# Attention with the relative product in two row tiles, and one PSUM bank for the odd jobs

## The chip, the cores and the metric

The kernel runs on one core of a Trainium2 chip. The metric is the device time of one execution in microseconds (us), a median over several runs. One execution was also recorded by the hardware profiler; its rows are what is quoted below. The engines are PE (TensorE; its weight loads have a row of their own, PEld), DVE (VectorE), ACT (ScalarE), POOL (GpSimd) and SP (SyncE, which here only issues transfers).

## The reference

A layer of three parts on 16 sequences of 512 tokens with 128 channels: a mixture-of-experts feed-forward, an attention with relative positions, and the same feed-forward again. The change is in the attention:

```python
q, k, v = proj(Wq, bq), proj(Wk, bk), proj(Wv, bv)          # 16 heads of 8
dist = clip(arange(s)[:, None] - arange(s)[None, :], -128, 128) + 128
rel_pos = rel_emb[dist]
scores = einsum('bhqd,bhkd->bhqk', q, k) + einsum('bhqd,qkd->bhqk', q, rel_pos)
attn = softmax(scores / sqrt(8))
local_ctx = einsum('bhqk,bhkd->bhqd', attn, v)
sigma_q = elu(q) + 1
global_attn = einsum('bhqk,hkv->bhqv', sigma_q, M) / (einsum('bhqk,hk->bhq', sigma_q, z) + 1e-6)[..., None]
out = (gate * local_ctx + (1 - gate) * global_attn) @ Wo.T + bo
```

## The kernel before

The two feed-forward parts are left as they are. The attention works through 16 sequences. A sequence has 8 items: four sets of four heads, times two halves of 256 queries. An item `c` has four quarters `k`, so that the attention is a stream of 512 quarters; each engine's order is written out by hand in its own `slot(c)`. Items run as a pipeline: in slot `c` PE makes the band product of item `c + 4`, the scores of item `c + 2` (for the maxima alone), the turned scores and exponents of item `c`, and the values of items `c - 1` and `c`. Besides these there are odd jobs, placed by a table of (item of the sequence, quarter): those of the coming sequence (`project`: turn the normalised input, project queries, keys and values) and those of the leaving one (`leave`: turn the attention outputs, the global attention, turn the mixed result, project it). A place is written (item of the sequence, quarter), as (0, 3).

One quarter on PE, in this order:

- `scores_turned` (L956): for two heads, two products of 256 columns each into `ps_t`. Each head sits in its own 32 rows of the array, which holds q and k in three parts of 8 rows. The row that carries the maxima comes by a transfer through `m_in`. A head's product waits until the exponent of the quarter before has read its half of `ps_t` (`exp_done`).
- `scores` (L984): one product of 512 columns for each of the other two heads, in the other two groups of rows, into `ps_s`.
- `add_turned` (L969): 8 (in two quarters of every eight, 2) transposes of 128 columns over the whole array that add the relative part `rel` to `ps_t`.
- `band_product` (L994): one product over all 128 rows, q times a table `rs` that holds the relative table for two heads side by side, zero in the rows of other heads; 512 columns into the one bank of `ps_r`.
- an odd job, if there is one (L1023 to L1084), into the bank `misc_p` (maxima and the coming sequence) or `misc_e` (the leaving one).
- `values` (L1009): eight column-tiled products into `ps_v`.

ACT runs, in a quarter, two exponents of `ps_t` (L1121), the copy of `ps_r` out of PSUM (L1130), then copies for odd jobs (L1139 the turned input `xT`, L1148 the keys `k32`). POOL sends the copied band to DRAM; SP reads it back with one column less per row, which makes it the relative part `rel` for item `c`. DVE takes the maxima of `ps_s + rel` (L1315), copies the turned maxima (L1325), and reads the odd jobs' results. SP issues, in order, the transfers of `rel`, of the maxima (L1262) and, in items 2 to 4 of a sequence, the 24 pieces of the coming sequence's queries and keys (L1270). The first band product of a sequence waits for all 12 query pieces (`q_in`).

## Time and profile before

| | |
|---|---|
| time, median of 3 runs | 2710.12 us (2702.3 to 2720.28) |
| the profiled execution's own time | 2691.08 us |
| its span, from the first instruction to the last | 2687.9 us |
| mean granted clock of TensorE | 0.884 |
| busy: PE, DVE, ACT, POOL | 78%, 56%, 52%, 42% |

The times before are those of whole executions; the span is what the rows below are measured in, from its start. The attention's stream of quarters stands at about 705 to 2068 us. Rows of PE give the start of a group of like instructions and the time to the end of its last one. Matmuls overlap, so a group's own length says less than the distance from its start to the next group's.

### The profile page before, as it was taken

To read this page: it belongs to the slowest core of one execution; us is meant where nothing else is said; L and a number is where in the kernel's file an instruction comes from. 1 tells how busy PE (TensorE), PEld (TensorE's weight loads), DVE (VectorE), ACT (ScalarE), POOL (GpSimd) and SP (SyncE) were. 2 spreads that over 40 slices of the span, in tenths; PEclk is the share of its full clock that TensorE was granted. 3 is DMA by queue.
4 is the path that set the end of the run, shared out by engine and by line. 5 is a ranking of instruction groups with operands and counts; after the bars stand their busy time and mean duration, and the time that the engine had idled before them with its cause. 6 is when DMAs were issued, how large, how long until landed. Compare 5 with 4: busy or idle time off the path is not lost. (4 is left out here: it accounts for less than half of the span.)

```text
span 2687.9 us, 48245 instructions
## 1 busy us (share of the span) xinstructions
PE 2106.8 (78%) x15592; PEld 1458.7 (54%) x15592; DVE 1515.0 (56%) x4196; ACT 1390.9 (52%) x2765; POOL 1132.6 (42%) x1600
## 2 busy tenths in 40 slices
PE   5565896721799999999999999999998656699660
PEld 3454675610456666666655666666665545477440
DVE  7564564532456666666756666666664656455341
ACT  3444564410466666666655656666664444466340
POOL 1665003466344443444434443445431256300556
PEclk9777998865699999999999999999999777899885
DMA  5244886632788878878888877878882114487662
GB/s 138 97 142 151 244 235 193 195 86 40 203 235 230 225 226 229 234 223 217 230 224 218 224 216 216 234 217 229 228 234 80 35 41 139 136 248 235 192 192 76
DMA packets 382766, 496.50 MB, mean 185 GB/s; under 512 B 43956, under 2 KB 316212, under 8 KB 382516
## 3 DMA queue, kind: packets, MB, share of 16 engines
q1 hardware_dynamic: 326964, 308.74, 43.8%
q0 software_dynamic: 53248, 184.07, 21.0%
q8 instruction: 126, 2.06, 0.3%
q14 instruction: 124, 1.02, 0.1%
q10 hardware_dynamic: 2304, 0.61, 0.1%
HBM read 252.56 MB, written 214.95 MB: 174 GB/s over the span
## 5 line engine op out<-in xcount | busy, mean ns | idle before, releaser
L1315 DVE CUSTOM_DVE_ANT_0 at_junk<-at_ps_s,at_rel 128x512 bf16<-128x512 f32 x1024 | 666.3, 688 | 400.8 <-PE at_ps_s L984 383.7
L1121 ACT ACTIVATE at_probs<-at_ps_t 128x512 f32<-128x512 f32 x1024 | 558.4, 595 | 499.7 <-PE at_ps_t L969 499.3
L969 PE MATMUL at_ps_t<-tab_ident,at_rel 128*128 128x128 f32 x3328 | 496.8, 290 | 0.0
L517 POOL DMA_INDIRECT ffn_zg<-rows_z,rows_home x256 | 249.3, 974 | 473.1 <-issue 398.4
L969 PEld LDWEIGHTS at_ps_t<-tab_ident,at_rel 128*128 128x128 f32 x3328 | 372.5, 146 | 82.2 <-issue 22.9
L507 POOL DMA_INDIRECT rows_x<-ffn_xe,rows_index x256 | 253.6, 990 | 258.9 <-ACT ffn_xe L459 181.9
L718 DVE TENSOR_TENSOR ffn_h<-ffn_silu,ffn_ps_gate 128x512 f32<-128x512 f32 x248 | 170.4, 687 | 329.3 <-ACT ffn_silu L480 250.4
L480 ACT ACTIVATE ffn_silu<-ffn_ps_mid 128x512 f32<-128x512 f32 x248 | 149.0, 601 | 396.1 <-PE ffn_ps_gate L319 234.9
L956 PE MATMUL at_ps_t<-at_qs,at_ks 25*128 25x256 f32 x2048 | 300.4, 335 | 58.5 <-DMA at_qs<-at_mrow 58.3
L956 PEld LDWEIGHTS at_ps_t<-at_qs,at_ks 25*128 25x128 f32 x2048 | 189.3, 188 | 283.2 <-ACT at_probs L1121 130.3
L1009 PE MATMUL at_ps_v<-at_probs,at_v 128*32 128x256 f32 x4096 | 336.1, 401 | 0.2 <-ACT at_probs L1121 0.2
L1130 ACT COPY at_src<-at_ps_r 128x512 f32<-128x512 f32 x512 | 304.2, 594 | 57.0 <-PE at_ps_r L994 30.5
L1178 POOL COPY at_far<-at_src 128x4 f32<-128x4 f32 x256 | 48.1, 188 | 593.3 <-ACT at_src L1130 590.7
L994 PE MATMUL at_ps_r<-tab_rs,at_qs 128*128 128x512 f32 x512 | 258.1, 504 | 29.8 <-DMA at_qs<-at_q_lo 15.4
L984 PE MATMUL at_ps_s<-at_ks,at_qs 24*128 24x512 f32 x1024 | 279.0, 512 | 0.5 <-DVE at_mx L1315 0.3
L319 PE MATMUL ffn_ps_out<-ffn_h_hi,ffn_w_expert 128*128 128x512 f32 x368 | 166.0, 451 | 125.8 <-ACT ffn_oT L435 96.9
L1185 POOL DMA_DIRECT2D at_band<-at_src x256 | 184.0, 719 | 144.8 <-POOL at_src L1179 134.0
L1195 POOL COPY at_rel<-at_far 128x1408 f32<-128x1408 f32 (+2 forms) x192 | 185.3, 1013 | 0.0
L664 DVE TENSOR_TENSOR ffn_h_lo<-ffn_h,ffn_h_hi 128x512 fp32r<-128x512 f32 x248 | 169.4, 683 | 0.2
L319 PE MATMUL ffn_ps_mid<-ffn_xT_hi,ffn_w_expert 128*128 128x512 f32 x368 | 160.6, 436 | 10.6 <-DVE ffn_h L718 9.9
L319 PEld LDWEIGHTS ffn_ps_out<-ffn_h_hi,ffn_w_expert 128*128 128x128 f32 x368 | 72.6, 197 | 172.0 <-issue 163.0
L429 ACT CAST ffn_h_hi<-ffn_h 128x512 fp32r<-128x512 f32 x248 | 152.6, 615 | 0.5 <-issue 0.5
(196 smaller groups left out, 3361.4 us busy)
## 6 DMA issues: line engine op xcount, KB each, us to landing
at_band<-at_src POOLq DMA_DIRECT2D x256, 574.0 KB, 4.9
at_rel<-at_band SPq DMA_DIRECT2D x512, 143.5 KB, 3.8
ffn_w_expert<-rows_w SPq DMA_DIRECT2D x92, 768.0 KB
ffn_xg<-rows_x SPq DMA_DIRECT2D x92, 256.0 KB
rows_z<-ffn_y SPq DMA_DIRECT2D x92, 256.0 KB
rows_x<-ffn_zero SPq DMA_DIRECT2D x46, 256.0 KB
at_qs<-at_q_hi SPq DMA_DIRECT2D x128, 64.0 KB
at_ks<-at_k_hi SPq DMA_DIRECT2D x128, 64.0 KB
```

Of the source, the lines that this page charges most:

```text
L319: ins = pe.matmul(out, lhs(a), rhs(b), start=start and i == 0, stop=stop and i == 2)
L507: pool.indirect_dma_start(rows.x[g], bass.IndirectOffsetOnAxis(index[:, q, k, t % PAIR * T + s, :], 0), xe[:, t % RX, k, s, :], None).then ...
L517: pool.indirect_dma_start(zg[:, t % RZ, k, s, :], None, rows.z[g], bass.IndirectOffsetOnAxis(home[:, q, k, t % PAIR * T + s, :], 0)).then_ ...
L956: pe.matmul(ps_t[:, i, HALF * n:HALF * (n + 1)], ks[rows, r, s, kb * P:(kb + 1) * P], q, start=(n == 0), stop=False, skip_group_check=True)
L969: ins = pe.matmul(ps_t[:, i, HALF * n + P * l:HALF * n + P * (l + 1)], rel[:, c % RREL, l, 2 * hp + i, kb * P:(kb + 1) * P], ident[:], sta ...
L984: pe.matmul(ps_s[:, i, :], qs[rows, r, s, rows_of(c, l)], ks[rows, r, s, :], start=True, stop=True).then_inc(s_done.sem, 1)
L994: pe.matmul(ps_r[:], qs[:, r, s, rows_of(c, l)], rs[:, 2 * hp:2 * hp + 2, :].rearrange("p h t -> p (h t)"), start=True, stop=True).then_in ...
L1009: ins = pe.matmul(ps_v[32 * g:32 * g + 32, 0:HALF], v[:, r, kb, at:at + 32], probs[:, kb // 2, g, kb % 2, :], start=(kb == 0), stop=(kb == ...
L1121: act.activation(probs[:, kp, 2 * hp + i].rearrange("p n q -> p (n q)"), ps_t[:, i, :], ACT.Exp).then_inc(exp_done.sem, 1)
L1130: act.copy(src[:, l, 2 * hp:2 * hp + 2, 0:BAND], ps_r[:].rearrange("p (h t) -> p h t", h=2)).then_inc(qr_out.sem, 1)
L1195: pool.tensor_copy(rel[:, c % RREL, l, :, key:S], far[:, c % RREL, l].broadcast_to([P, HG, S - key])).then_inc(fill_done.sem, 1)
L1315: dve.tensor_tensor_reduce(out=junk[:, i, :], in0=ps_s[:, i, :], in1=rel[:, c % RREL, l, h, :], scale=1.0, scalar=-3e38, op0=ALU.add, op1= ...
```

## The change

`band_product` becomes two products of 256 columns, one for each head, each in that head's own 32 rows (24 used), into two PSUM banks of `ps_r`. The table `rs` shrinks to one copy of the relative table in all four row groups. The product moves ahead: it now stands behind `scores` and ahead of `add_turned`, and ACT copies `ps_r` ahead of the two exponents and no longer behind them.

The second bank of `ps_r` is taken from the odd jobs: `misc_p` and `misc_e` become one bank `misc`. Every odd job is put at a place where the one before has been read, and waits for that are added: turning the outputs moves from (0, 3), (1, 0), (1, 2), (2, 0) to (7, 3), (0, 0), (0, 3), (1, 3), and waits at (0, 3) for ACT's copy of `xT` and at (1, 3) for ACT's `k32`; turning the mixed result moves from (4, 1) to (4, 3), its copy from (4, 2) to (5, 0), the projection from (4, 3) to (5, 2), and the addition to X from (5, 0) to (5, 3).

```diff
-    TURN_OUT = ((0, 3), (1, 0), (1, 2), (2, 0))
+    TURN_OUT = ((7, 3), (0, 0), (0, 3), (1, 3))
     GLOBAL = ((2, 2), (3, 0))
-    TURN_MIXED, MIXED_OUT, PROJECT_OUT = (4, 1), (4, 2), (4, 3)
-    LOCAL = ((1, 0), (1, 1), (1, 3), (2, 1))
+    TURN_MIXED, MIXED_OUT, PROJECT_OUT, ADD_OUT = (4, 3), (5, 0), (5, 2), (5, 3)
+    LOCAL = ((0, 0), (0, 1), (1, 0), (2, 0))
...
-        ps_r = ps("ps_r", [P, S])
+        ps_r = ps("ps_r", [P, 2, S])
         ps_v = ps("ps_v", [P, S])
-        misc_p = ps("misc_p", [P, S])
-        misc_e = ps("misc_e", [P, S])
+        misc = ps("misc", [P, S])
...
                 qr_out.wait(pe, j, k)
-                pe.matmul(ps_r[:], qs[:, r, s, rows_of(c, l)],
-                          rs[:, 2 * hp:2 * hp + 2, :].rearrange("p h t -> p (h t)"),
-                          start=True, stop=True).then_inc(qr_done.sem, 1)
+                for i in range(2):
+                    rows = slice(32 * (2 * hp + i), 32 * (2 * hp + i) + ROW)
+                    ins = pe.matmul(ps_r[:, i, 0:BAND], qs[rows, r, s, rows_of(c, l)], rs[rows, :], start=True, stop=True)
+                ins.then_inc(qr_done.sem, 1)
...
-                if (c - 1) % PER == 1 and b is not None:
+                if before == 0 and e is not None:
+                    pe.wait_ge(o_step.sem, o_step.at(e, 4))
+                elif before == 1 and b is not None:
                     pe.wait_ge(q32_done.sem, q32_done.at(b, 1))
...
+                elif before == 3 and e is not None:
+                    pe.wait_ge(g_step.sem, g_step.at(e, 6))
+                elif before == 5 and e is not None:
+                    pe.wait_ge(mixedT_done.sem, mixedT_done.at(e, 1))
+                elif before == 6 and e is not None:
+                    pe.wait_ge(y_done.sem, y_done.at(e, 1))
-                pe.transpose(misc_p[:, 0:P], mx[:, c % R2, :], ident[:]).then_inc(m_turned.sem, 1)
...
+            def turn_out(c, b, p):
+
+                if p == 0:
+                    pe.wait_ge(oc_done.sem, b * PER + PER - 1)
+                    pe.wait_ge(m_row.sem, m_row.at(min(c + 1, ITEMS - 1), 1))
+                else:
+                    pe.wait_ge(o_step.sem, o_step.at(b, 2 * p))
+                if p == 2:
+                    pe.wait_ge(oc_done.sem, b * PER + PER)
+                    maximum_left(c)
+                    if coming(c) is not None:
+                        pe.wait_ge(xT_done.sem, xT_done.at(coming(c), 1))
+                elif p == 3:
+                    maximum_left(c)
+                    if coming(c) is not None:
+                        pe.wait_ge(k32_done.sem, k32_done.at(coming(c), 1))
+                for s in range(SETS):
+                    ins = pe.transpose(misc[:, s * P:(s + 1) * P], oc[:, p, s, :], ident[:])
+                ins.then_inc(o_turned.sem, 1)
...
                     if item(c + 2) is not None:
                         scores(c + 2, k)
+                    if item(c + 4) is not None:
+                        band_product(c + 4, k)
                     if item(c) is not None:
                         add_turned(c, k)
-                    if item(c + 4) is not None:
-                        band_product(c + 4, k)
...
                 for k in range(4):
+                    if item(c + 4) is not None:
+                        band_out_of_psum(c + 4, k)
                     if item(c) is not None:
                         exponent(c, k)
-                    if item(c + 4) is not None:
-                        band_out_of_psum(c + 4, k)
...
-                elif place == (5, 0):
+                elif place == ADD_OUT:
...
-    tables.rs = sb("rs", [P, 4, 2 * P], F32R)
+    tables.rs = sb("rs", [P, 2 * P], F32R)
```

What is left out of it: `misc` for `misc_p` and `misc_e` wherever they are read, the waits on the bank in the other odd jobs, and fewer steps on DVE to build `rs` during the first feed-forward.

How this stands on the engines, at three places. First PE at (1, 3): the quarter's turned scores, scores, transposes, band product and values. Before:

```order
L956 MATMUL at_ps_t<-at_qs,at_ks 128x256 [waits at_exp_done]
L956 MATMUL at_ps_t<-at_qs,at_ks 128x256
L956 MATMUL at_ps_t<-at_qs,at_ks 128x256 [waits at_exp_done]
L956 MATMUL at_ps_t<-at_qs,at_ks 128x256
L984 MATMUL at_ps_s<-at_ks,at_qs 128x512 [waits at_max_done] x2
L969 MATMUL at_ps_t<-tab_ident,at_rel 128x128 x8
L994 MATMUL at_ps_r<-tab_rs,at_qs 128x512 [waits at_qr_out]
L1009 MATMUL at_ps_v<-at_probs,at_v 32x256 [waits at_exp_done]
L1009 MATMUL at_ps_v<-at_probs,at_v 32x256 x3
```

And with the change, PE at the same place:

```order
L955 MATMUL at_ps_t<-at_qs,at_ks 128x256 [waits at_exp_done]
L955 MATMUL at_ps_t<-at_qs,at_ks 128x256
L955 MATMUL at_ps_t<-at_qs,at_ks 128x256 [waits at_exp_done]
L955 MATMUL at_ps_t<-at_qs,at_ks 128x256
L983 MATMUL at_ps_s<-at_ks,at_qs 128x512 [waits at_max_done] x2
L995 MATMUL at_ps_r<-tab_rs,at_qs 128x256 [waits at_qr_out]
L995 MATMUL at_ps_r<-tab_rs,at_qs 128x256
L968 MATMUL at_ps_t<-tab_ident,at_rel 128x128 x8
L1086 MATMUL at_misc<-tab_ident,at_oc 128x128 [waits at_k32_done,at_m_row,at_o_step]
L1086 MATMUL at_misc<-tab_ident,at_oc 128x128 x3
L1009 MATMUL at_ps_v<-at_probs,at_v 32x256 [waits at_exp_done]
L1009 MATMUL at_ps_v<-at_probs,at_v 32x256 x3
```

The band product is halved and stands ahead of the transposes, and a turn of the outputs that waits for `k32` stands ahead of the values.

Second, PE at (4, 0), where the first band product of the next sequence waits for its queries. Before:

```order
L984 MATMUL at_ps_s<-at_ks,at_qs 128x512 [waits at_max_done] x2
L969 MATMUL at_ps_t<-tab_ident,at_rel 128x128 x8
L994 MATMUL at_ps_r<-tab_rs,at_qs 128x512 [waits at_qr_out,at_q_in1]
L1009 MATMUL at_ps_v<-at_probs,at_v 32x256 [waits at_exp_done]
L1009 MATMUL at_ps_v<-at_probs,at_v 32x256 x3
```

And with the change, PE at (4, 0):

```order
L983 MATMUL at_ps_s<-at_ks,at_qs 128x512 [waits at_max_done] x2
L995 MATMUL at_ps_r<-tab_rs,at_qs 128x256 [waits at_qr_out,at_q_in1]
L995 MATMUL at_ps_r<-tab_rs,at_qs 128x256
L968 MATMUL at_ps_t<-tab_ident,at_rel 128x128 x8
L1009 MATMUL at_ps_v<-at_probs,at_v 32x256 [waits at_exp_done]
L1009 MATMUL at_ps_v<-at_probs,at_v 32x256 x3
```

The wait for the queries now has the eight transposes behind it.

Third, ACT from (0, 2) to (0, 3), where `xT` is copied. Before:

```order
L1121 ACTIVATE at_probs<-at_ps_t 128x512 [waits at_t_done,at_pv_done]
L1121 ACTIVATE at_probs<-at_ps_t 128x512 [waits at_t_done]
L1130 COPY at_src<-at_ps_r 128x2x256 [waits at_band_out1,at_qr_done]
L1121 ACTIVATE at_probs<-at_ps_t 128x512 [waits at_t_done] x2
L1130 COPY at_src<-at_ps_r 128x2x256 [waits at_qr_done]
L1139 COPY at_xT<-at_misc_p 128x512 [waits at_v_proj,at_xT_turned]
```

And with the change, ACT in the same two quarters:

```order
L1165 COPY at_src<-at_ps_r 128x2x256 [waits at_band_out1,at_qr_done]
L1156 ACTIVATE at_probs<-at_ps_t 128x512 [waits at_t_done,at_pv_done]
L1156 ACTIVATE at_probs<-at_ps_t 128x512 [waits at_t_done]
L1165 COPY at_src<-at_ps_r 128x2x256 [waits at_qr_done]
L1156 ACTIVATE at_probs<-at_ps_t 128x512 [waits at_t_done] x2
L1174 COPY at_xT<-at_misc 128x512 [waits at_v_proj,at_xT_turned]
```

The copy of the band has moved ahead of each pair of exponents; the copy of `xT` still stands behind the pair of its quarter.

## Rows read from the trace of the kernel before

**Rows 1.** Windows: busy us of each engine, granted clock, DMA share, GB/s; 13 sequences.

```profile
794.00:1907.00 1113.00, 1058.88 (x9738) 687.00 (x9730) 713.96 (x2213) 690.16 (x1315) 499.97 (x871) 0.96 0.81 225
```

**Rows 2.** Timeline of PE, a plain quarter: start, us, engine, line, operation, operands.

```profile
1594.09 0.39 PE L956 MATMUL at_ps_t<-at_qs,at_ks 25*128 25x256 f32 x2
1594.11 0.50 PE L984 MATMUL at_ps_s<-at_ks,at_qs 24*128 24x512 f32 x2
1594.32 0.29 PE L956 MATMUL at_ps_t<-at_qs,at_ks 25*128 25x256 f32 x2
1594.54 1.09 PE L969 MATMUL at_ps_t<-tab_ident,at_rel 128*128 128x128 f32 x8
1595.39 0.48 PE L994 MATMUL at_ps_r<-tab_rs,at_qs 128*128 128x512 f32 x1
1595.80 0.64 PE L1009 MATMUL at_ps_v<-at_probs,at_v 128*32 128x256 f32 x8
1596.37 0.39 PE L956 MATMUL at_ps_t<-at_qs,at_ks 25*128 25x256 f32 x2
...
1596.81 0.44 PE L969 MATMUL at_ps_t<-tab_ident,at_rel 128*128 128x128 f32 x2
```

**Rows 3.** Timeline of ACT in the same quarter and the next one.

```profile
1595.23 1.09 ACT L1121 ACTIVATE at_probs<-at_ps_t 128x512 f32<-128x512 f32 x2 [1.13 <-PE at_ps_t L969]
1596.20 0.59 ACT L1130 COPY at_src<-at_ps_r 128x512 f32<-128x512 f32 x1
1597.24 1.08 ACT L1121 ACTIVATE at_probs<-at_ps_t 128x512 f32<-128x512 f32 x2 [0.44 <-PE at_ps_t L969]
```

**Rows 4.** Timeline of PEld, weight loads of the same quarter.

```profile
1594.09 0.19 PEld L956 LDWEIGHTS at_ps_t<-at_qs,at_ks 25*128 25x128 f32 x2 [0.41 <-ACT at_probs L1121]
...
1594.20 0.19 PEld L956 LDWEIGHTS at_ps_t<-at_qs,at_ks 25*128 25x128 f32 x2
```

**Rows 5.** Timeline of PE in the last four items, which have no band product.

```profile
2044.95 1.97 PE L969 MATMUL at_ps_t<-tab_ident,at_rel 128*128 128x128 f32 x8
2046.85 1.08 PE L1009 MATMUL at_ps_v<-at_probs,at_v 128*32 128x256 f32 x8
...
2048.35 1.09 PE L969 MATMUL at_ps_t<-tab_ident,at_rel 128*128 128x128 f32 x8
2049.38 0.64 PE L1009 MATMUL at_ps_v<-at_probs,at_v 128*32 128x256 f32 x8
...
2050.61 0.66 PE L969 MATMUL at_ps_t<-tab_ident,at_rel 128*128 128x128 f32 x4
```

**Rows 6.** Timeline of PE at (2, 0), a quarter with two odd jobs.

```profile
1154.46 1.05 PE L1046 MATMUL at_misc_p<-tab_wv,at_xT 128*128 128x128 f32 x8
1155.35 0.60 PE L1062 MATMUL at_misc_e<-tab_ident,at_oc 128*128 128x128 f32 x4
1155.88 0.64 PE L1009 MATMUL at_ps_v<-at_probs,at_v 128*32 128x256 f32 x8
```

**Rows 7.** Lines of ACT: count, busy us, mean ns, idle before.

```profile
L1148 ACT ACTIVATE at_k<-at_misc_p,tab_bk 128x512 f32<-128x512 f32 x16 | 11.4, 712 | 1.5 <-PE at_misc_p L1042 1.5
```

**Rows 8.** Timeline of DVE, the maxima of item 3 copied, in two sequences.

```profile
1158.37 0.28 DVE L1325 CAST at_mrow<-at_misc_p 8x128 fp32r<-8x128 f32 x1
...
1243.04 0.28 DVE L1325 CAST at_mrow<-at_misc_p 8x128 fp32r<-8x128 f32 x1
```

**Rows 9.** Timeline of PE at (4, 0) and the start of (4, 1).

```profile
1174.90 0.39 PE L956 MATMUL at_ps_t<-at_qs,at_ks 25*128 25x256 f32 x2 [2.08 <-DMA at_qs<-at_mrow]
...
1177.10 0.50 PE L994 MATMUL at_ps_r<-tab_rs,at_qs 128*128 128x512 f32 x1 [0.67 <-DMA at_qs<-at_q_lo]
1177.53 1.06 PE L1009 MATMUL at_ps_v<-at_probs,at_v 128*32 128x256 f32 x8
1178.52 0.58 PE L956 MATMUL at_ps_t<-at_qs,at_ks 25*128 25x256 f32 x2
...
1179.26 1.93 PE L969 MATMUL at_ps_t<-tab_ident,at_rel 128*128 128x128 f32 x8
```

More of the change, by code:

```diff
@@ L1012, in values, with maximum_left @@
                 ins.then_inc(pv_done.sem, 1)
+            def maximum_left(c):
+                if item(c + 1) is not None:
+                    pe.wait_ge(m_row.sem, m_row.at(item(c + 1), 1))
             def turn_maximum(c):
-                j, b = c, coming(c - 1)
+                j, before = c, (c - 1) % PER
+                b, e = coming(c - 1), leaving(c - 1)
                 pe.wait_ge(max_done.sem, max_done.at(j, 2 * HG))
                 m_row.wait(pe, j, 0)
-                if (c - 1) % PER == 1 and b is not None:
+                if before == 0 and e is not None:
+                    pe.wait_ge(o_step.sem, o_step.at(e, 4))
+                elif before == 1 and b is not None:
@@ L1025, in project @@
+                pe.transpose(misc[:, 0:P], mx[:, c % R2, :], ident[:]).then_inc(m_turned.sem, 1)
             def project(c, k):
-                b, place = coming(c), (c % PER, k)
+                b, e, place = coming(c), leaving(c), (c % PER, k)
                 if place == (0, 2):
                     pe.wait_ge(xn_done.sem, xn_done.at(b, 1))
-                    if item(c + 1) is not None:
-                        pe.wait_ge(m_row.sem, m_row.at(item(c + 1), 1))
+                    maximum_left(c)
@@ L1036, in project @@
                     pe.wait_ge(xT_done.sem, xT_done.at(b, 1))
[L1037 removed]
+                    if e is not None:
+                        pe.wait_ge(o_step.sem, o_step.at(e, 6))
+                    pe.matmul(misc[:], wq[:], xT[:], start=True, stop=True).then_inc(q_proj.sem, 1)
                 elif place == (1, 2):
                     pe.wait_ge(q32_done.sem, q32_done.at(b, 1))
[L1040 to L1041 removed]
@@ L1102, in slot @@
                         leave(c, k)
+                    if item(c) is not None and (c % PER, k) == TURN_OUT[0]:
+                        turn_out(c, c // PER, 0)
                     if k < 2 and item(c - 1) is not None:
@@ L1147, in project @@
                     klo_done.wait(act, b, 0)
-                    act.activation(k32[:], misc_p[:], ACT.Identity, bias=bk[:, 0:1]).then_inc(k32_done.sem, 1)
+                    act.activation(k32[:], misc[:], ACT.Identity, bias=bk[:, 0:1]).then_inc(k32_done.sem, 1)
                 elif place == (4, 1):
```

92 lines of the change are left out of this document (43 added, 49 removed).

## The prediction

> **What bounds the kernel now.** I read the windows first, then one quarter on PE and ACT, then the quarters without a band product, then the places where PE waits for a transfer. Over thirteen sequences PE is busy 1058.88 of 1113.00 us, at a granted clock of 0.96 [rows 1]. That looks as if only PE's own work counted, so that half a product fewer in each of the 512 quarters would be time gained. One quarter says more. Call T the start of a quarter's transposes. In a plain one T is 1594.54, the band product starts at 1595.39, the values at 1595.80, the next quarter's turned scores at 1596.37 and its transposes at 1596.81 [rows 2]: 2.27 us, with PE never idle. But a second loop runs through ACT and has the same length: the first exponent starts 0.69 after T, when the first head's transposes are done, the pair takes 1.09, and 0.05 after its end (1596.32) the turned scores of 1596.37 go [rows 2, 3]. The second head's products need the second exponent, and from there to the transposes is 0.44: 0.69 + 1.09 + 0.05 + 0.44 = 2.27. The last four items have no band product. There T to the values is 1.03 and no longer 1.26, so the array saves 0.23; yet T to T is still 2.26 (2048.35 to 2050.61) [rows 5]. So a plain quarter is bound by the loop from the transposes through the exponents to the next products. Taking PE's work away gives nothing there; lengthening what stands between exponent and transposes costs in full.
>
> The other bound is a transfer. At (4, 0) PE idles 2.08 us for the maxima of item 4, and then the band product waits again for the queries of the next sequence, until 1177.10, which is 2.20 after the products at 1174.90 [rows 9]. SP issues the maxima ahead of the last four query pieces, so this order holds in every sequence that has a next one, 15 of them.
>
> **The change, part by part.** *The band product leaves the place behind the transposes*: 0.23 less on PE in every quarter (1.26 less 1.03) [rows 2, 5].
>
> *It joins the row-tiled stage.* Its two products sit in the same groups of 32 rows as the turned scores, behind their two products. The trace has no third product in one group of rows, so I bound it. The second load of a group starts 0.11 after the first (1594.09, 1594.20), while the first products are still in flight, and the second products start 0.12 after it, at 1594.32 [rows 2, 4]. A third load and product in the same rhythm comes 0.11 later, and the transposes with it. From below the cost is 0, if the scores in the other rows (512 columns) hide it; but the scores (1594.11 + 0.50) end together with the second products (1594.32 + 0.29), so they leave no slack. From above it is 0.23, the whole distance from the first products to the second, if load and product can't overlap in one group. I take 0.11, by the loads.
>
> *The copy moves ahead of the exponents.* A product of 256 columns is recorded 0.29 long and starts 0.22 before the transposes [rows 2], so the copy can start about 0.1 after T. Two ACT operations follow each other by 0.49 (1.09 less 0.60), so the exponents can start 0.60 after T. In a quarter with eight transposes that is before 0.69 and costs nothing. In one with two the exponents could start at 0.43 (1596.81 to 1597.24) [rows 2, 3]; they now start at 0.60.
>
> So a plain quarter becomes 0.69 + 1.09 + 0.05 + 0.55 = 2.38, and one with two transposes 0.60 + 1.09 + 0.05 + 0.55 = 2.29 (2.01 by the same sum before). Where an odd job fills PE, the array's own chain counts: 1.03 + 0.57 + 0.55 = 2.15 and the job. A turn of four transposes is 0.44, a projection 0.89 (1154.46 to 1155.35) [rows 6].
>
> *New waits at (0, 3) and (1, 3).* With one bank the turn of the outputs has to wait until ACT has copied `xT`, or `k32`. That copy stands behind the pair of exponents of the same quarter, whose transposes PE has only just issued. An operation behind the pair starts 0.97 after it (1595.23, 1596.20) [rows 3]. So `xT` (0.59, as another copy of that size) is ready at T + 0.69 + 0.97 + 0.59 + 0.05 = 2.30, and `k32` (0.71 [rows 7]) at 2.42, where PE would turn at 0.94, behind its eight transposes: waits of 1.36 and 1.48. Behind the waiting turn PE's queue holds the values and the whole next quarter, so nothing hides them.
>
> *The query wait moves ahead of the transposes at (4, 0)*, so the transposes now start behind it. From the copied maxima of item 3 (1158.37 + 0.28) to the products of (4, 0) is 16.25 us, which SP's chain sets and the change leaves alone. Then come the wait of 2.20, 0.45 for load, product and switch (0.33 at full clock, 0.66 at half), 1.90 for eight transposes at half clock (2044.95 to 2046.85), 0.99 for the values and 0.74 + 0.2 to the next transposes: 22.7. Before, it is 20.6 (1158.65 to 1179.26) [rows 5, 8, 9]. Cost: 2.1. The clock is at its lower level there, since the values at 1177.53 take 0.99 to the next products and those of the plain quarter 0.57.
>
> *The new places.* The jobs of the leaving sequence stand apart from those of the coming one, which is in the next sum. The addition on DVE at (5, 3) and the waits for DVE in the turns of the maxima I cost at nothing: DVE is busy 64% [rows 1] and each reader has most of a quarter. Without that cover each costs up to 0.4 a sequence. The smaller `rs` saves some DVE steps under the first feed-forward, where nothing waits for them.
>
> **The sum of a sequence.** From T of (4, 1) to T of (2, 1) of the next sequence are 24 quarters. Nine are plain: 9 x 2.38 = 21.4. Five have two transposes and at most a turn of the maxima: 5 x 2.29 = 11.5. Four carry a turn of four, (4, 3), (7, 3), (0, 0), (0, 2): 4 x 2.59 = 10.4. Three carry a projection of eight over eight transposes, (1, 2), (2, 0), (5, 2): 3 x 3.04 = 9.1. (1, 0) has a projection over two: 2.40. (0, 3) and (1, 3) are 2.59 + 1.36 and 2.59 + 1.48: 8.0. Together 62.8, and 1.8 from T of (2, 1) to the copied maxima (1155.88 + 0.57 + 0.44 to 1158.65), unchanged: 64.6. Before, the same stretch lasts 64.1 (1179.26 to 1243.32) [rows 6, 8, 9]. So it loses 0.5, in which 0.12 gained in each quarter full of jobs, and the leaving jobs' old waits, are paid back by the loop and the two new waits. With the 2.1 at (4, 0) a sequence is 2.6 longer. Fifteen of those (the first has nothing to turn out, the last nothing to fetch): 39 us. On the profiled execution's own 2691.08 that is 2730. The median of the runs shown stands 19 above that execution, so I predict **2749 us**.
>
> **Rivals.**
>
> *The array is what counts* (faster). If every quarter gave back the array's 0.12 (0.23 less 0.11), 512 of them would save 61 us: 2649. For it speaks PE's busy share [rows 1]; against it that the quarters without a band product take 2.26 and not 2.04 [rows 5]. It needs the exponents to come sooner, which nothing in the change does.
>
> *The third product of a row group comes in series* (slower still). Then the change does not do what it says: the two heads don't run beside the scores but behind the turned scores, at 0.23 a quarter. The 24 quarters cost 0.12 more each, 2.9, and 0.2 at (4, 0): 3.1 x 15 = 46 more, 2795. The loads [rows 4] speak against it. The Trainium skill, "TensorE: Matmul & The Clock Gate", under packing small matmuls, says that a weight load overlaps matmuls in flight only where their row groups differ, and by that this rival would be the forecast. The trace differs: the second load of the same group starts 0.11 after the first, with its group's first product recorded as running until 1594.48.
>
> *No change.* The band product hides beside the scores after all (0 instead of 0.11), which takes 24 x 0.11 = 2.6 a sequence back and ends at 2710; or the wait at (4, 0) shrinks because longer quarters elsewhere leave the query pieces less company in the queues: each 1 us of it is 15 us. The quarters that come out longer speak a little for the second. It decides for no change if the two together are worth 0.8 us a sequence or more.
>
> **How the numbers follow.** A measurement of this kernel can't tell less than about 1%, 27 us, from no change. The forecast's own bounds are 2715 to 2775: 0.5. No change, 2685 to 2725: 0.26. Serial products, 2775 to 2810: 0.16. Faster, 2640 to 2683: 0.08. The range that leaves out 0.2 is 2690 to 2800. Slower by over 1% (above 2737) is about 0.7 of the forecast and all of the serial case: 0.52. Within 1%: 0.39. Faster by over 1%: 0.09.
>
> **What the next profile would show.** Right: plain quarters of about 2.38 from transposes to transposes, with PE idle some 0.2 before the second head's turned scores, for the exponent; transposes 0.55 behind the first products where nothing waits; 1.03 from T to the values; gaps of about 1.4 ahead of the turn at (0, 3), ended by ACT's copy of `xT`, and at (1, 3), ended by `k32`; a wait of about 2 for the queries ahead of the transposes at (4, 0); a lower busy share of PE. Wrong: plain quarters at or under 2.27, or transposes 0.67 behind the first products. The forecast as a whole is wrong if DVE's reads of the one bank make PE wait in many quarters, or if the queries land with the maxima.

## The result, and the profile after

| | before | after |
|---|---|---|
| time, median (range) of 10 runs each | 2702.86 us (2695.37 to 2720.89) | 2753.11 us (2742.99 to 2763.24) |
| ratio, with its 95% interval | | 1.0177 (1.0148 to 1.0205) |
| the profiled execution: time, span, mean granted clock | 2691.08, 2687.9, 0.884 | 2754.28, 2751.2, 0.883 |
| PE busy | 2106.8 us | 2097.0 us |

The changed kernel is slower by 1.8%, and the time is the predicted one within 4 us. Two terms of the sum were nevertheless wrong, in opposite directions.

The page of after, costliest groups: count, busy us, mean ns, idle time ahead and what ended most of it. Two lines of the page of before stand behind it.

```profile
L1156 ACT ACTIVATE at_probs<-at_ps_t 128x512 f32<-128x512 f32 x1024 | 559.7, 597 | 45.7 <-PE at_ps_t L968 37.5
L1165 ACT COPY at_src<-at_ps_r 128x512 f32<-128x512 f32 x512 | 301.1, 588 | 537.8 <-PE at_ps_r L995 485.3
L955 PEld LDWEIGHTS at_ps_t<-at_qs,at_ks 25*128 25x128 f32 x2048 | 231.7, 189 | 306.6 <-ACT at_probs L1156 200.3
L995 PE MATMUL at_ps_r<-tab_rs,at_qs 24*128 24x256 f32 x1024 | 228.8, 315 | 56.9 <-DMA at_qs<-at_q_lo 40.7
```

```profile
L1121 ACT ACTIVATE at_probs<-at_ps_t 128x512 f32<-128x512 f32 x1024 | 558.4, 595 | 499.7 <-PE at_ps_t L969 499.3
L956 PEld LDWEIGHTS at_ps_t<-at_qs,at_ks 25*128 25x128 f32 x2048 | 189.3, 188 | 283.2 <-ACT at_probs L1121 130.3
```

The exponents (L1156) hardly wait any more; the copy ahead of them (L1165) does. The loads of the turned scores (L955) wait 200.3 us for exponents, 70 more than before (L956).

A plain quarter of after, (2, 3), timeline of PE, which answers to [rows 2].

```profile
1274.91 0.39 PE L955 MATMUL at_ps_t<-at_qs,at_ks 25*128 25x256 f32 x2
1274.92 0.50 PE L983 MATMUL at_ps_s<-at_ks,at_qs 24*128 24x512 f32 x2
1275.13 0.28 PE L955 MATMUL at_ps_t<-at_qs,at_ks 25*128 25x256 f32 x2
1275.25 0.28 PE L995 MATMUL at_ps_r<-tab_rs,at_qs 24*128 24x256 f32 x2
1275.46 1.09 PE L968 MATMUL at_ps_t<-tab_ident,at_rel 128*128 128x128 f32 x8
1276.48 0.64 PE L1009 MATMUL at_ps_v<-at_probs,at_v 128*32 128x256 f32 x8
1277.05 0.62 PE L955 MATMUL at_ps_t<-at_qs,at_ks 25*128 25x256 f32 x3
1277.29 0.50 PE L983 MATMUL at_ps_s<-at_ks,at_qs 24*128 24x512 f32 x2
...
1277.63 0.28 PE L995 MATMUL at_ps_r<-tab_rs,at_qs 24*128 24x256 f32 x1
1277.84 0.33 PE L968 MATMUL at_ps_t<-tab_ident,at_rel 128*128 128x128 f32 x1
```

And ACT in it, as [rows 3].

```profile
1275.56 0.59 ACT L1165 COPY at_src<-at_ps_r 128x512 f32<-128x512 f32 x1 [0.91 <-PE at_ps_r L995]
1276.15 1.08 ACT L1156 ACTIVATE at_probs<-at_ps_t 128x512 f32<-128x512 f32 x2
```

T to T is 1277.84 - 1275.46 = 2.38. The exponents start 0.69 after T and end at 1277.23; the second head's products and the scores go at 1277.29, 0.55 ahead of the transposes. The band products of the first stage start 0.12 behind the second turned products, and the transposes 0.21 behind them. T to the values is 1.02.

The waits at (0, 3) and (1, 3), timeline of PE: the turn of the outputs.

```profile
1251.50 1.09 PE L968 MATMUL at_ps_t<-tab_ident,at_rel 128*128 128x128 f32 x8
1253.89 0.63 PE L1086 MATMUL at_misc<-tab_ident,at_oc 128*128 128x128 f32 x4 [1.31 <-ACT at_xT L1174]
...
1263.22 1.09 PE L968 MATMUL at_ps_t<-tab_ident,at_rel 128*128 128x128 f32 x8
1265.73 0.63 PE L1086 MATMUL at_misc<-tab_ident,at_oc 128*128 128x128 f32 x4 [1.41 <-ACT at_k L1183]
```

PE turns 2.39 and 2.51 after T. Where the query wait now stands, (3, 3) and (4, 0), timeline of PE, as [rows 9]:

```profile
1285.17 0.87 PE L955 MATMUL at_ps_t<-at_qs,at_ks 25*128 25x256 f32 x3 [1.11 <-ACT at_probs L1156]
...
1289.27 0.39 PE L955 MATMUL at_ps_t<-at_qs,at_ks 25*128 25x256 f32 x2 [1.40 <-DMA at_qs<-at_mrow]
...
1291.97 0.39 PE L995 MATMUL at_ps_r<-tab_rs,at_qs 24*128 24x256 f32 x2 [2.19 <-DMA at_qs<-at_q_lo]
1292.29 1.82 PE L968 MATMUL at_ps_t<-tab_ident,at_rel 128*128 128x128 f32 x8
```

The wait of 1.11 at 1285.17 is new and was not foreseen. ACT's timeline shows why: the copy, now ahead of the exponents, waits for the transfer that still reads its target.

```profile
1284.03 0.59 ACT L1165 COPY at_src<-at_ps_r 128x512 f32<-128x512 f32 x1 [2.24 <-DMA at_band<-at_src]
1284.52 1.09 ACT L1156 ACTIVATE at_probs<-at_ps_t 128x512 f32<-128x512 f32 x2
```

Reading the start of every quarter's transposes off PE's timeline, the medians of 14 inner sequences are:

| T to T | before | predicted | after |
|---|---|---|---|
| plain, (2, 3) and (6, 3) | 2.27 | 2.38 | 2.38 |
| plain, (4, 2), (6, 0), (6, 2), (7, 2) | 2.33 | 2.38 | 2.43 |
| two transposes, (7, 0), (7, 1) | 2.11, 1.94 | 2.29 | 2.28, 2.28 |
| turn of four, (0, 0), (7, 3) | 2.33, 2.27 (no turn) | 2.59 | 2.59, 2.58 |
| projection, (1, 2), (2, 0) | 3.56, 3.59 (with a turn) | 3.04 | 3.01, 3.04 |
| (0, 3), (1, 3) | 2.71, 2.27 | 3.95, 4.07 | 4.08, 4.18 |

The mean sums of four stretches, T to T in us, one profiled execution each, and the ratios of the experiments below:

| kernel | ratio | (3, 2) to (6, 0) | (6, 0) to (0, 0) | (0, 0) to (2, 1) | (2, 1) to (3, 2) |
|---|---|---|---|---|---|
| before | 1 | 30.6 | 18.6 | 24.6 | 11.7 |
| after | 1.0177 | 31.2 | 19.7 | 26.6 | 12.0 |
| e1 order back | 1.0605 | 33.3 | 20.3 | 32.5 | 12.4 |
| e2 schedule only | 1.0229 | 31.1 | 19.0 | 28.7 | 11.7 |
| e3 ACT first | 1.0028 | 30.8 | 19.9 | 23.5 | 12.0 |
| e4 query wait back | 1.0172 | 30.9 | 19.8 | 26.6 | 12.0 |
| e5 reorder | 0.9907 | 31.8 | 18.3 | 23.3 | 11.3 |
| e6 clock kept | 1.0180 | 31.5 | 19.7 | 26.5 | 12.0 |
| e7 products twice | 1.0464 | 33.2 | 20.5 | 28.1 | 12.6 |
| e8 schedule, ACT first | 0.9970 | 31.1 | 18.6 | 23.9 | 11.7 |
| e9 reorder, early pieces | 0.9880 | 30.8 | 18.4 | 23.2 | 11.4 |
| e10 before, early pieces | 0.9886 | 29.2 | 18.7 | 24.8 | 11.7 |
| e11 e9, keys on POOL | 0.9890 | 31.9 | 18.3 | 23.3 | 11.4 |
| e12 e10, keys on POOL | 0.9995 | 31.4 | 19.1 | 24.8 | 11.7 |

The profiled execution of e1 is one of its longer ones, at a mean clock of 0.849, so its sums stand somewhat high; that of e12 is 14 us over its median, that of e5 16 us under. From before to after a sequence grew from 85.5 to 89.4. Only 0.6 of it lies in the stretch with the query wait; 1.9 lies between (0, 0) and (2, 1).

### The profile page after: what moved, and what is told of

It reads as the page before. It is cut to its first block and busy times, and to the rows that moved or that the text cites. A ratio compares the mean times of both kernels' runs of the same rounds, so it can differ in the third digit from the quotient of the medians.

```text
span 2751.2 us, 49351 instructions
## 1 busy us (share of the span) xinstructions
PE 2097.0 (76%) x16104; PEld 1469.4 (53%) x16104; DVE 1517.6 (55%) x4190; ACT 1425.1 (52%) x2765; POOL 1135.9 (41%) x1600
## 3 DMA queue, kind: packets, MB, share of 16 engines
q14 instruction: 124, 1.02, 0.1%
## 5 line engine op out<-in xcount | busy, mean ns | idle before, releaser
L1156 ACT ACTIVATE at_probs<-at_ps_t 128x512 f32<-128x512 f32 x1024 | 559.7, 597 | 45.7 <-PE at_ps_t L968 37.5
L1165 ACT COPY at_src<-at_ps_r 128x512 f32<-128x512 f32 x512 | 301.1, 588 | 537.8 <-PE at_ps_r L995 485.3
L955 PE MATMUL at_ps_t<-at_qs,at_ks 25*128 25x256 f32 x2048 | 361.7, 337 | 55.2 <-DMA at_qs<-at_mrow 32.8
L955 PEld LDWEIGHTS at_ps_t<-at_qs,at_ks 25*128 25x128 f32 x2048 | 231.7, 189 | 306.6 <-ACT at_probs L1156 200.3
L995 PE MATMUL at_ps_r<-tab_rs,at_qs 24*128 24x256 f32 x1024 | 228.8, 315 | 56.9 <-DMA at_qs<-at_q_lo 40.7
L983 PE MATMUL at_ps_s<-at_ks,at_qs 24*128 24x512 f32 x1024 | 270.4, 515 | 1.4 <-DVE at_mx L1350 1.3
L995 PEld LDWEIGHTS at_ps_r<-tab_rs,at_qs 24*128 24x128 f32 x1024 | 149.1, 194 | 65.0 <-DMA at_qs<-at_q_lo 44.5
```

The source lines that it names most:

```text
L955: pe.matmul(ps_t[:, i, HALF * n:HALF * (n + 1)], ks[rows, r, s, kb * P:(kb + 1) * P], q, start=(n == 0), stop=False, skip_group_check=True)
L983: pe.matmul(ps_s[:, i, :], qs[rows, r, s, rows_of(c, l)], ks[rows, r, s, :], start=True, stop=True).then_inc(s_done.sem, 1)
L995: ins = pe.matmul(ps_r[:, i, 0:BAND], qs[rows, r, s, rows_of(c, l)], rs[rows, :], start=True, stop=True)
L1156: act.activation(probs[:, kp, 2 * hp + i].rearrange("p n q -> p (n q)"), ps_t[:, i, :], ACT.Exp).then_inc(exp_done.sem, 1)
L1165: act.copy(src[:, l, 2 * hp:2 * hp + 2, 0:BAND], ps_r[:, :, 0:BAND]).then_inc(qr_out.sem, 1)
```

## The experiments

Each ratio is to the kernel before on the same chip.

**e1, the product back behind the transposes.**

```diff
-                    if item(c + 4) is not None:
-                        band_product(c + 4, k)
                     if item(c) is not None:
                         add_turned(c, k)
+                    if item(c + 4) is not None:
+                        band_product(c + 4, k)
...
-                    if item(c + 4) is not None:
-                        band_out_of_psum(c + 4, k)
                     if item(c) is not None:
                         exponent(c, k)
+                    if item(c + 4) is not None:
+                        band_out_of_psum(c + 4, k)
```

> The changed kernel (2753 us, before 2703) with one part undone: the two row-tiled band products stand behind the transposes again, and ACT's copy of them behind the pair of exponents. Row tiling, two banks, one odd-job bank and the new places stay. The theory (the loop transposes, exponents, next products sets the plain quarter; ACT's copies set the waits at (0, 3) and (1, 3); the query wait ahead of the transposes costs at (4, 0)): plain quarters go from 2.38 back to 2.27, quarters with two transposes from 2.28 to 2.01, (4, 0) gives back 2.1, and the waits at (0, 3) and (1, 3) grow by 0.49 each, since the band copy now stands between the exponents and the copies of xT and k32. From T of (4, 1) to T of (2, 1): 9 x 2.27 + 5 x 2.01 + 4 x 2.60 + 3 x 3.05 + 2.40 + 9.0 + 1.8 = 63.2, where before has 64.1: 0.9 x 15 = 14 under before, 2690. The rival that the place doesn't matter, because what was lost went to the new places of the odd jobs: 2745 to 2755. The rival that the array's time counts: the array does the same work as in the changed kernel, so also about 2750.

Measured: 1.0605 (1.0547 to 1.0663), against every theory. PE's timeline of a quarter at (6, 2), at full clock:

```profile
1471.75 1.09 PE L968 MATMUL at_ps_t<-tab_ident,at_rel 128*128 128x128 f32 x8
1472.77 0.39 PE L995 MATMUL at_ps_r<-tab_rs,at_qs 24*128 24x256 f32 x2
1473.09 0.64 PE L1009 MATMUL at_ps_v<-at_probs,at_v 128*32 128x256 f32 x8
```

The two products side by side cost 0.32 there (1472.77 to 1473.09) where I had put 0.12, and the full-array product cost 0.24 (1.26 less 1.02). With a job behind them it is 0.41: the job starts 1.34 after T, and 0.93 in after. So in this place row tiling makes the product dearer, not cheaper. The turns at (0, 3) and (1, 3) wait longer besides, and the clock falls behind them: (1, 0) and (2, 0) take a mean of 3.6 and 5.2 and not 2.4 and 3.0.

**e2, the schedule alone**: the full-array product and its table, in their old place, and ACT's copy of it behind the exponents; one odd-job bank and the new places stay.

```diff
-                for i in range(2):
-                    rows = slice(32 * (2 * hp + i), 32 * (2 * hp + i) + ROW)
-                    ins = pe.matmul(ps_r[:, i, 0:BAND], qs[rows, r, s, rows_of(c, l)], rs[rows, :], start=True, stop=True)
-                ins.then_inc(qr_done.sem, 1)
+                pe.matmul(ps_r[:], qs[:, r, s, rows_of(c, l)],
+                          rs[:, 2 * hp:2 * hp + 2, :].rearrange("p h t -> p (h t)"),
+                          start=True, stop=True).then_inc(qr_done.sem, 1)
```

> The kernel before with the new places and the one odd-job bank alone: the band product is the full-array product of 512 columns again, behind the transposes, with the copy behind the exponents. The theory: plain quarters 2.27, two transposes 2.01, and the quarters that fill PE cost 0.12 more than with row tiling (8 of them, 0.9 a sequence), so 63.2 + 0.9 = 64.1 from T of (4, 1) to T of (2, 1), which is what before has: 2703, between 2690 and 2715. The waits at (0, 3) and (1, 3) then eat what the leaving jobs' old waits had cost. The rival that the new places are what the change lost by: 2740 or more. The rival that the array's time counts: 512 x 0.12 above the changed kernel, 2815.

Measured: 1.0229 (1.0185 to 1.0274), not 1.00. The schedule alone loses as much as the whole change. Part of it is the clock. Windows of (0, 3) and (1, 0) in e2, then in after: length, PE busy, granted clock, DMA share, GB/s.

```profile
1249.78:1254.25 4.47, 2.91 (x32) 1.00 0.56 189
1254.25:1258.31 4.06, 4.06 (x24) 0.58 0.73 214
```

```profile
1250.94:1255.02 4.08, 2.77 (x32) 1.00 0.62 188
1255.02:1257.38 2.36, 2.36 (x25) 1.00 0.79 224
```

In e2 the turn waits 1.56, since the band copy too stands ahead of the copy of `xT`, and most of (1, 0) runs at the lower level here; after the wait of 1.31 in the changed kernel it does not. Of the 14 inner sequences of e2, all with this wait, (1, 0) has the lower level in 4, and (2, 0), behind a wait of 1.66, in 6; in after neither has it in any.

**e3, ACT's copies first.**

```diff
+                    if coming(c) is not None and (c % PER, k) in ((0, 3), (1, 3)):
+                        project(c, k)
                     if item(c + 4) is not None:
                         band_out_of_psum(c + 4, k)
                     if item(c) is not None:
                         exponent(c, k)
-                    if coming(c) is not None:
+                    if coming(c) is not None and (c % PER, k) not in ((0, 3), (1, 3)):
                         project(c, k)
```

> The changed kernel with ACT's copies of xT at (0, 3) and k32 at (1, 3) ahead of that quarter's band copy and exponents, instead of behind them. The theory: what they copy is in the bank a quarter earlier, ACT is idle when it comes to them, and so the turns of the outputs at (0, 3) and (1, 3) no longer wait: 4.08 and 4.18 become 2.58 each, 3.1 x 15 = 47 less, 2706. If the copies hold up that quarter's exponents by what they last (0.59 and 0.71), the gain is 1.8 x 15 = 27: 2726. The rival that the turns wait for something else (DVE's reads of the one bank, the sums of the outputs), so that the wait stays: 2750.

Measured: 1.0028 (0.9996 to 1.0059), 1.5% or 40 us under the changed kernel, where 47 had been expected. (0, 3) and (1, 3) are 2.58 each, and (0, 0) to (2, 1) falls from 26.6 to 23.5. The two waits are real, cost 3.1 a sequence, and are the order on ACT alone.

**e4, the query wait back behind the transposes**, at (4, 0) alone.

```diff
-                    if item(c + 4) is not None:
+                    late = (c % PER, k) == (4, 0)
+                    if item(c + 4) is not None and not late:
                         band_product(c + 4, k)
                     if item(c) is not None:
                         add_turned(c, k)
+                    if item(c + 4) is not None and late:
+                        band_product(c + 4, k)
```

> The changed kernel with the band product at (4, 0) alone behind the transposes again, and its ACT copy behind the exponents: one quarter of 32. The theory: the query wait no longer holds back the transposes and exponents of (4, 0), which gives 2.1 x 15 = 31 back: 2722. The rival that the wait only moves, because the exponents were not what came last there: 2750.

Measured: 1.0172 (1.0125 to 1.0220): the rival. Windows of (4, 0), (4, 1), (4, 2) in after, then in e4:

```profile
1289.27:1295.05 5.78, 3.59 (x24) 0.78 1.04 240
1295.05:1297.68 2.63, 2.63 (x29) 0.84 0.64 146
1297.68:1299.95 2.27, 2.27 (x29) 1.00 0.64 201
```

```profile
1285.89:1290.17 4.28, 3.06 (x24) 0.79 1.02 217
1290.17:1294.24 4.07, 4.07 (x30) 0.50 0.80 213
1294.24:1296.77 2.53, 2.53 (x28) 0.81 0.86 278
```

(4, 0) gets 1.5 shorter and (4, 1) 1.4 longer, at the lower level. From (3, 2) to (6, 0) it is 30.9 and not 31.2. The means of 14 sequences say the same: from the products of (4, 0) to T of (4, 1) it is 4.7 before, 6.5 in after and 4.7 again in e4, and from there to T of (6, 0) it is 18.5, 18.5 and 20.0.

**e6, the clock kept**: e4, and at (4, 0) two products that nobody reads, ahead of the wait for the maxima.

```diff
+                    if (c % PER, k) == (4, 0) and item(c) is not None and coming(c) is not None:
+                        pe.wait_ge(m_row.sem, m_row.at(c, 1))
+                        for _ in range(2):
+                            pe.matmul(misc[:], wq[:], xT[:], start=True, stop=True)
```

> The kernel of the run with the query wait behind the transposes (2749), with two more products of 512 columns at (4, 0), ahead of the wait for the maxima of item 4, into the odd-job bank, which is free there (0.9 us each at full clock; their result is not used). They give PE work in a wait of 1.9 us. The theory formed from that run: what (4, 0) gained was given back in (4, 1) because the granted clock stands at its lower level there (0.50 over 4.07 us); if PE has work in the wait, the clock stays at its upper level through (4, 0) and (4, 1), the transposes of (4, 0) take 1.02 and not 1.90, its values 0.57 and not 1.01, and (4, 1) takes 2.4 and not 3.5: about 2.4 x 15 = 36 less, 2713. The rival that the given-back time is a wait for a transfer whichever way PE gets there: 2749. The rival that the products simply hold up what follows: up to 1.8 x 15 = 27 more, 2776.

Measured: 1.0180 (1.0133 to 1.0226). Windows of (4, 0), (4, 1) and of (5, 2) in the same sequence:

```profile
1298.00:1301.37 3.37, 2.43 (x26) 1.00 1.08 216
1301.37:1303.63 2.26, 2.26 (x30) 1.00 0.99 285
...
1314.48:1320.52 6.04, 6.04 (x32) 0.52 0.96 257
```

The clock stayed at its upper level at (4, 0) and (4, 1), as expected (in 11 of 14 sequences at both), and nothing was gained: PE came to waits at (4, 2) to (5, 0) instead, and the lower level came at (5, 2). So it is not the clock at (4, 1) that takes back e4's gain. That the clock has no part in it is not shown: from (3, 2) to (6, 0), which takes 31.5, its mean is 0.90, as in e4; the lower level moved to a later quarter.

**e7, the band products twice.**

```diff
-                for i in range(2):
+                for i in (0, 1, 0, 1):
                     rows = slice(32 * (2 * hp + i), 32 * (2 * hp + i) + ROW)
```

> The changed kernel with the two band products issued twice, into the same places (the second pair repeats the first): the suspected cost doubled. The theory, 0.11 for a load and a product of one more in each row group, between the second exponent and the transposes: each of the 512 quarters is longer by 0.11, 56 in all, 2809. The rival of serial products in a row group: 0.23 each, 118 in all, 2871. The rival that the products hide beside the scores: 2753.

Measured: 1.0464 (1.0421 to 1.0507), 2.9% or 78 us over the changed kernel. In PE's timeline the stage of one quarter:

```profile
1310.48 0.39 PE L955 MATMUL at_ps_t<-at_qs,at_ks 25*128 25x256 f32 x2
...
1310.70 0.28 PE L955 MATMUL at_ps_t<-at_qs,at_ks 25*128 25x256 f32 x2
1310.82 0.40 PE L995 MATMUL at_ps_r<-tab_rs,at_qs 24*128 24x256 f32 x4
1311.15 1.09 PE L968 MATMUL at_ps_t<-tab_ident,at_rel 128*128 128x128 f32 x8
```

From the first products to the transposes it is 0.67 (1310.48 to 1311.15) where nothing waits, against 0.55 in after and 0.44 before: each further pair costs 0.12 and neither 0 nor 0.23. That is 0.12 x 512 = 61 of the 78. Most of the rest are quarters at the lower clock: (2, 0), (4, 1), (5, 2) have means of 3.6, 3.7, 4.1 against 3.0, 2.6, 3.2.

**e8, the schedule alone with ACT's copies first**: e2 with e3's edit.

> The kernel of the run with the new places and the one odd-job bank alone (2764), with ACT's copies of xT and k32 at (0, 3) and (1, 3) ahead of the exponents. The theory (the schedule loses by the turns that wait for these copies, and by the lower clock in the quarter behind each such wait): (0, 3) 4.55 to 2.71, (1, 3) 4.56 to 2.71, (1, 0) 2.84 to 2.48, (2, 0) 3.85 to 3.16, 4.7 a sequence: 4.7 x 15 = 71 less, 2693. The rival that the one bank costs by itself, through the other waits for its readers: 2740 or more. Against the run with row tiling and ACT's copies first (2711) it then shows what row tiling is worth without these waits.

Measured: 0.9970 (0.9940 to 1.0000). Without the two waits the new schedule costs nothing; 2.6% hung on them. Against e3 (1.0028), which has the row-tiled product beside the scores and the copy ahead of the exponents, the full-array product is 0.6% better; which of the two differences makes it was not tried apart.

**e5, e3 with the scores and the band product ahead of the turned scores.**

```diff
-                    if item(c) is not None:
-                        scores_turned(c, k)
                     if item(c + 2) is not None:
                         scores(c + 2, k)
                     if item(c + 4) is not None:
                         band_product(c + 4, k)
+                    if item(c) is not None:
+                        scores_turned(c, k)
```

> The kernel of the run with ACT's copies first (2711), and on PE the scores and the band product ahead of the turned scores, so that they fill the time in which the turned scores wait for the second exponent. The theory (a plain quarter is the loop transposes, exponents, products; the third product costs 0.11 between the second exponent and the transposes): the 0.11 leaves the loop, plain quarters go from 2.38 to 2.27 and those with two transposes from 2.28 to 2.17, some 20 of the 32 quarters of a sequence: 20 x 0.11 x 16 = 35 less, 2676. The rival that the array's time counts: the same products in another order, 2711. The rival that the scores now wait for DVE's maxima with the turned scores queued behind them: above 2711, by what those waits last.

Measured: 0.9907 (0.9873 to 0.9941), 33 us under e3 as expected, and faster than both kernels. PE's timeline:

```profile
1360.39 1.09 PE L968 MATMUL at_ps_t<-tab_ident,at_rel 128*128 128x128 f32 x8
...
1362.09 0.50 PE L983 MATMUL at_ps_s<-at_ks,at_qs 24*128 24x512 f32 x2
1362.10 0.38 PE L995 MATMUL at_ps_r<-tab_rs,at_qs 24*128 24x256 f32 x2
1362.32 0.40 PE L955 MATMUL at_ps_t<-at_qs,at_ks 25*128 25x256 f32 x4
1362.65 1.09 PE L968 MATMUL at_ps_t<-tab_ident,at_rel 128*128 128x128 f32 x8
```

T to T is 2.26: the same products on the same array, 0.12 sooner, because what does not need the exponent no longer stands behind what does. The array's own rival is out.

**e9 and e10, the pieces issued half an item earlier**, in e5 and in the kernel before.

```diff
-    QUERIES_IN = ((2, 0), (2, 1), (3, 0))
-    KEYS_IN = ((3, 1), (4, 0), (4, 1))
+    QUERIES_IN = ((1, 1), (2, 0), (2, 1))
+    KEYS_IN = ((3, 0), (3, 1), (4, 0))
```

> The kernel of the run with the scores and the band product ahead of the turned scores (ratio 0.9907), and SP's issues of the query and key pieces one half item earlier each (queries at (1, 1), (2, 0), (2, 1), keys at (3, 0), (3, 1), (4, 0)). The theory formed from the runs so far: from T of (3, 2) to T of (6, 0) the kernel before takes 30.6, the changed one 31.2, the one with the query wait moved back 30.9, the one with the clock kept 31.5, this run's base 31.8, because SP's issues and their transfers end last there, whatever PE does in between; pieces issued earlier land earlier, the wait for the queries at (4, 0) (61 us in 15 waits in the base, 10.7 of them in the first) goes, and with it the stretch at the lower clock: 4 to 7 a sequence, 60 to 105 in all, ratio 0.95 to 0.97. The rival that the stretch is bound by the sum of all transfers, in which order ever: 0.99, no change to the base.

> The kernel before with SP's issues of the query and key pieces one half item earlier each, and nothing else. By the theory that these issues and their transfers set the time from T of (3, 2) to T of (6, 0) (30.6): 3 to 5 less a sequence, 45 to 75 in all, ratio 0.972 to 0.983; the difference to the run with the same issues and the changed row-tiled stage then shows what row tiling is worth where no transfer ends last. The rival that the sum of the transfers is the bound: 1.00.

Measured: 0.9880 (0.9838 to 0.9922) and 0.9886 (0.9850 to 0.9923). PE's waits over the attention in e5, then in e9:

```profile
PE at_ps_r L995 <- DMA at_qs<-at_q_lo: 55.2, 15, 5.3
PE at_ps_t L955 <- DMA at_qs<-at_mrow: 8.8, 7, 2.5
```

```profile
PE at_ps_t L955 <- DMA at_qs<-at_mrow: 32.7, 25, 3.2
...
PE at_ps_r L995 <- DMA at_qs<-at_q_lo: 0.8, 1, 0.8
```

The query wait is gone from e9, and most of what it cost came back as waits for the maxima and as quarters at the lower clock. The stretch shrank by 1.0 in e9 and 1.4 in e10, not by 3 to 7. The kernel before gains 1.1% from this, e5 none that can be measured. With the early pieces, then, the row-tiled stage of e9 is worth nothing measurable over the full-array product of e10.

**e11 and e12, the key pieces issued by POOL**, in e9 and e10. They go out later, too: SP issued eight of the twelve in item 3, POOL issues four there and eight in item 4.

```diff
+            def keys_in(c):
...
+                    for m in range(HG * n, HG * n + HG):
...
+                        pool.dma_start(ks[at:at + HD, b % R2].bitcast(F32),
+                                       (k_hi, k_lo, k_hi)[a][32 * h:32 * h + 32, :].bitcast(F32)).then_inc(k_in[b % R2].sem, 16)
```

> The kernel of the run with the pieces issued earlier (ratio 0.988), and the twelve transfers of the key pieces issued by POOL in items 3 and 4 and no longer by SP, whose queue there issues without a pause (0.67 to 1.2 us for each piece, 0.4 to 0.5 for each row group of the relative table) and is the reason, by the one theory, that 30.8 from (3, 2) to (6, 0) don't shrink. By it SP is rid of some 9 us of issues in that stretch, the relative table and the maxima go out earlier, and the stretch falls to 27 or less: 4 x 15 = 60, ratio 0.966 or less. The rival that the transfers themselves are the bound, whoever issues them (the transfer engines are busy 0.85 of that stretch): 0.985 to 0.99. A second rival that POOL's issues (0.7 each, 8.6 a sequence) hold up its band transfers: 0.99 or more.

> The kernel before with the pieces issued earlier (ratio 0.9886) and the key pieces issued by POOL, in the same way. By the theory that SP's issues set the stretch from (3, 2) to (6, 0) (29.2 there): 2 to 4 less a sequence, 30 to 60 in all, ratio 0.966 to 0.977. By the rival that the transfers are the bound: 0.985 to 0.99. The difference to the other run of this pair shows what the row-tiled stage with its scores first is worth over the full-array product.

Measured: 0.9890 (0.9846 to 0.9934) and 0.9995 (0.9966 to 1.0025). The stretch did not shrink (31.9 and 31.4); e12 loses 1.1% against e10. That SP's issues don't set the stretch doesn't follow, since what they gave back may have been lost on POOL or by the later pieces. PE's waits in e11 show the second rival at work: the copy of the band is late (24.1 us, where e9 has 2.5).

```profile
PE at_ps_r L995 <- ACT at_src L1165: 24.1, 20, 2.7
PE at_ps_t L955 <- DMA at_qs<-at_mrow: 16.5, 15, 2.1
```

## Why the prediction was right in its time, and wrong in two steps

*The loop* was right: plain quarters 2.38, two transposes 2.28, T to the values 1.02. That the array's saving doesn't count is shown by e5, which changes the order alone. A part of the plain quarters, with 2.43, is 0.05 over the sum. They are as much longer before, 2.33 for 2.27: their first exponent starts 0.75 after T and not 0.69 in both kernels, though before has the copy behind it. The sum took all nine from one quarter; why these differ is open. The 0.44 for a turn of four is not in [rows 6], where it is 0.53 to the values, but came out right (2.59).

*The third product of a row group* was right at 0.11: 0.55 for the stage, and e7 adds 0.12 for one more. The serial rival is out. The Trainium skill, "TensorE: Matmul & The Clock Gate", Part 3 under what overlaps, lets a weight load overlap running matmuls only in another row group. The trace differs: loads and products of one group are 0.12 apart, while each product is recorded 0.28 long. The profile models the ends of products, so it is the starts that carry this.

*The waits at (0, 3) and (1, 3)* were right: turns at T + 2.40 and 2.50 for a predicted 2.30 and 2.42, waits of 1.31 and 1.41 for 1.36 and 1.48, and e3 takes them away whole.

*The query wait at (4, 0)* is the first step that failed. The wait did move ahead of the transposes, with 2.19 in the sequence shown and a mean of 2.0; what is wrong is that this costs 2.1 a sequence. The stretch around it grew by 0.6, and e4 gave back nothing measurable. The sum treated the transposes and values of (4, 0) as time added behind the wait, and stopped at the next transposes. Up to there it was nearly right, 1.8 for 2.1 (6.5 less 4.7). It didn't ask what is late next: PE, freed earlier in e4, runs (4, 1) at the lower clock or meets the next maxima too early. Nor did the change leave the way there alone: from the copied maxima of item 3 to the products of (4, 0), which the sum has at 16.25 on both sides from one sequence, the mean fell from 17.3 to 16.7. Over kernels whose other stretches differ by several us, from (3, 2) to (6, 0) is 29.2 to 31.9 (e1 and e7 aside), whether the query wait stands before or behind the transposes, is gone (e9), or the clock is kept at (4, 0) and (4, 1) (e6). What sets it is not settled. The query wait alone doesn't. PE's clock and SP's issues are not ruled out: the mean clock of the stretch is 0.90 in before, e4 and e6 and 0.91 in after, and e11 and e12 changed more than the issues. For the transfers speaks that in twelve sequences of after the windows of this stretch have a DMA share of 0.82 to 0.89, where 794 to 1907 us has 0.79; against it that before has 0.85 from (2, 1) to (3, 2), where PE never waits. No kernel moved fewer bytes, so that is argued and not shown.

*The rest of the sequence*, put at 0.5, is the second: from (6, 0) to (3, 2) the mean grew from 55.0 to 58.3, by 3.3. The sum set the two waits against gains in the full quarters and the old waits of the leaving jobs. It took before from one sequence, whose 62.3 from (4, 1) to (2, 1) is 0.5 over the mean of 61.8. And after has 64.8 there, for the 62.8 of the sum, which puts waits for transfers at nothing and the clock at its upper level throughout. Quarter (5, 3) takes 2.9 for 2.38, waiting for the maxima of item 6; (0, 3) and (1, 3) are 0.1 over the sum each; and some quarters run at the lower level in some of 14 sequences, (4, 1) in 8, (7, 2) in 3, with a mean of 2.7 for 2.38. From (6, 0) to (0, 0) the mean clock is 0.96, and was 1.00.

One more wait was missed, in (3, 2), which lies in the stretch of the query wait: the copy waits for the band's transfer with the exponents now queued behind it. (3, 2) has a mean of 3.1 for 2.38. No run takes this wait away alone; in e8, with the copy behind the exponents, (3, 2) is 2.4 and not the 2.8 of e3. Of PE's waits for exponents (15.1 us in 40 waits over the attention of after, none listed before) two thirds stand at (5, 0) and (7, 0), quarters with two transposes, whose length the sum took from ACT and which have means of 2.35 and 2.32 for 2.29.

So 1.5 too much at (4, 0) stood against 2.8 too little elsewhere, and a sequence lost 3.9 in the profiled executions for a predicted 2.6. By the medians the loss is 50 us for a predicted 39. That the time came out within 4 us is luck: the two errors cancel in part, and the median of before is now 7 lower than the one the sum went out from. By the runs the change loses through ACT's order: the two copies cost 1.5% of the 1.8%, and what e3 leaves over is within measurement of zero.

The text said that the measurement can't tell less than 1%. Its intervals here are about 0.3 to 0.6% to either side.

## What to carry to other kernels

When two users are put on one buffer, look in each engine's queue at what the release stands behind: here a copy whose source was ready a quarter earlier stood behind two exponents, and moving it ahead of them, and the other such copy, won back all but what can't be told from no change. In an in-order queue, what does not need the late result goes ahead of what does (e5), and the row-tiled product cost less among row-tiled products than between full-array transposes and column-tiled values (e1). Before a wait is priced by what stands behind it, ask what else is late at the end of that stretch; a stretch that nearly keeps its length while PE's work in it is moved about may have its bound elsewhere, and what that is takes a run of its own to show.

## What the hardware showed

- Changing how the array is divided seems to cost time of its own. Behind eight transposes a full-array product starts 0.85 after T (1594.54 to 1595.39 [rows 2]); column-tiled values in after, and the row-tiled pair in e1, start 1.02 after T, 0.17 later; a full-array job in after starts 0.93 after T. What follows the pair starts another 0.32 later, whether column-tiled values or a full-array job, where a pair that joins the row-tiled stage takes 0.11. That the division of the array is the reason fits these places and was not tried apart.
- The same wait is followed by the lower clock in some sequences and not in others. The waits of 1.31 and 1.41 in after left the granted clock of the next quarter at 1.00 in all 14 inner sequences. The wait of 1.56 in e2 was followed by a lower one in 4 of 14, as in the (1, 0) shown, at 0.58 and 4.06 us where most others take 2.48; in e7 the wait of 1.41 was, too, in 4 of 14 ((2, 0) at 0.64 to 0.65).
- Less waiting did not come out as less time: in after 2.19 us went into the wait for the queries, and in the sequence of e4 shown the 1.5 us that (4, 0) got shorter went into (4, 1) at a clock of 0.50, but for 0.1. That the one stands in for the other was not tried apart.
